# Eight heads' powers in five full chunks of keys, and values placed on these rows by transfers inside SBUF

## The chip, the cores and the metric

One Trainium2 chip, all 8 cores. The 32 sequences are split four to a core, and every core runs the same program on its own sequences. The metric is the device time of the slowest core, in microseconds (us). A core has TensorE (PE in the profile, PEld for its weight loads), VectorE (DVE), ScalarE (ACT), GpSimd (POOL) and SyncE (SP), which here only issues transfers.

## What is computed

Eight layers follow one another on a stream x of shape 32 x 128 tokens x 128, each added to the stream: attention x0, a tree network, attention x1, a mixture of experts, slot attention, a gated network, a third attention and a mixing layer. The change is in x0 and x1. Both are attention of 16 heads of 8 dimensions, from 128 tokens to 77 context keys, without a mask in x0, clipped and masked in x1:

```python
score = jnp.einsum('bhqd,bhkd->bhqk', q, k) / jnp.sqrt(jnp.float32(HEAD_DIM))
weights = jax.nn.softmax(score, axis=-1)
attn = jnp.einsum('bhqk,bhkd->bhqd', weights, v)
attn = attn.transpose(0, 2, 1, 3).reshape(B, S, EMB)
return _linear(attn, Wo, bo)
```

## The kernel before

The program is a list of phases (Start, x0, tree, x1, experts, ...). Each phase writes each engine's instructions by hand, in order, and engines meet on semaphores only. `HeadsAttention` is x0 (run 0) and x1 (run 1, `follows`); `HeadsContext` holds a layer's keys and values; both layers share the buffers of `HeadsBuffers`.

The work of an attention is cut into eight **units**: unit i is sequence j = i // 2 and half a set of heads, i % 2, so 8 heads. A unit goes through these steps:

- scores (L643): two products on PE (an f32 product shows as two instructions) into two PSUM banks;
- softmax: in x0, DVE takes the largest (L677) and subtracts it (L679). In x1, DVE clips and masks (L665) and takes the largest (L670), and POOL subtracts (L686), or DVE (L674) in the first and the last unit;
- exps (L844): ACT writes the 8 x 77 powers into rows padded to 96 a head;
- for each group g of four heads (4 x 96 = 384 = 3 chunks of 128): three PE transposes (`turn_powers`, L766), one ACT copy of 384 columns out of PSUM (`take_powers`, L852), three products of 36 columns (`sum_values`, L780), one for each chunk, against values that lie on the same padded rows, with a column of ones for each head that gives the divisor;
- after both halves of a sequence: ACT copies the sums (L860), DVE divides (L900, L903).

On PE unit i is in this order: turn (i,0), scores of unit i+2, turn (i,1), sum (i,0), side work, sum (i,1). On ACT: copy (i,0), copy (i,1), exps of i+1, then side work. After unit 5 the order is written out: turns and sums of units 6 and 7 alternate, and the transpose of the next layer's input (L275) stands ahead of sum (7,0).

The values are made in PSUM by PE (`make_v`, L469) with keys on the partitions, and are put on padded rows in nine pieces, each a copy of some partitions and one head in four, 128 columns wide: in x0 all nine by ACT (L507), four after the queries of the first pair of sequences and five after the transposed input of the second, just ahead of the first exps; in x1, whose context is made as side work of x0, five by ACT at i = 2 and four by DVE (L516) at i = 3. The padded tensor is zeroed and given its ones by memsets ahead of that (L425, L437): by DVE for x0, by POOL for x1.

SP issues all loads at the start, in order; nothing makes it wait between them.

```python
        for i in range(self.UNITS - 2):
            turn_powers(i, 0)
            if i + 2 < self.UNITS:
                self.scores(pe, i + 2)
            ...
            turn_powers(i, 1)
            sum_values(i, 0)
            ...
            self.aside.aside(pe, "tensor", i)
            sum_values(i, 1)
```

Of the kernel before, what the change touches and what calls it, by code (L numbers as in the profile page):

```python
# [27 lines left out]
SEQS = ALL_SEQS // CORES  # L28
# [298 lines left out]
class Start(Phase):  # L327
# [5 lines left out]
    def sync(self, sp):  # L333
# [11 lines left out]
        self.x1.load_mask(sp)  # L345
        chip.w["tree_out"].load(sp)
# [5 lines left out]
        chip.w["mix"].load(sp)  # L352

# [15 lines left out]
    def gpsimd(self, pool):  # L369
# [4 lines left out]
        self.attention.fill(pool)  # L374
        pool.wait_ge(chip.consts_set, 3)
# [3 lines left out]
class HeadsContext:  # L379
# [15 lines left out]

    MOVED = [(0, 0, 0, 96, 0), (0, 1, 96, 128, 0), (1, 1, 0, 32, 32), (1, 1, 32, 64, 64),
# [3 lines left out]
    def __init__(self, chip, name, k_bank, v_bank, b_bank, by_scalar, clipped):  # L400
        self.chip, self.name, self.clipped = chip, name, clipped
        self.by_scalar = by_scalar
        self.v_parts = 2 + (by_scalar < len(self.MOVED))
# [5 lines left out]
        self.v = sb(f"{name}_v", [128, SEQS, QUADS, self.CHUNKS, self.WIDTH])  # L409
        self.bias = sb(f"{name}_bias", [128, DIM])  # L410
        self.filled, self.k_made, self.k_ready, self.own_ready, self.v_made, self.v_ready = (
            sem(f"{name}_{t}") for t in ("filled", "k_made", "k_ready", "own_ready", "v_made",
                                         "v_ready"))
# [13 lines left out]
    def fill(self, instructions, engine):  # L427

        self.fill_zeros(instructions)
        self.fill_ones(instructions, engine)  # L430
# [51 lines left out]
    def take_bias(self, dve):  # L482
        dve.wait_ge(self.v_made, 2)
# [4 lines left out]
    def piece(self, at):  # L488
# [5 lines left out]
                    "p (b g h d) -> p b g h d", b=SEQS, g=QUADS, h=QUAD)[:, :, :, h])  # L494
# [6 lines left out]
    def take_v_by_act(self, act, first=0, last=None):  # L501
        last = self.by_scalar if last is None else last
# [5 lines left out]
        if last == self.by_scalar:  # L508
            done.then_inc(self.v_ready, 1)

    def take_v(self, dve):
        dve.wait_ge(self.v_ready, 1)
        self.wait_v(dve)
        for at in range(self.by_scalar, len(self.MOVED)):
            out, made = self.piece(at)
            last = self.chip.nc.vector.tensor_copy(out, made)  # L516
        last.then_inc(self.v_ready, 1)
# [12 lines left out]
    def aside(self, engine, what, i):  # L530
# [4 lines left out]
        elif what == "tensor" and i == 4:  # L535
# [2228 lines left out]
```

## Time and profile before

| | |
|---|---|
| median of 3 runs | 218.85 us (217.83 to 218.85) |
| profiled execution | 217.56 us |
| its span, slowest core | 215.7 us (core 5); the eight cores 213.6 to 215.7 |
| attention x0 on that core | from the start to about 40 us |
| attention x1 on that core | about 75 to 110 us |
| PE busy, share of the span | 92% |

The span runs from the first to the last instruction of a core; the profiled execution's own time is 1.9 us more. Times of instructions are us from the span's start. A busy PE is not a PE at its peak, since its instructions are pipelined; what an instruction costs in a row of them is better read from the chain of waits, which counts each stretch of time once.

### The profile page before, as it was taken

The page shows a single profiled execution, that of the slowest core. Times are in us where ns is not written, and L with a number is a line of the kernel's source. Part 1 is how long each engine was busy: PE and PEld are TensorE (multiplying, and loading weights), DVE is VectorE, ACT ScalarE, POOL GpSimd, SP SyncE. Part 2 cuts the span into 40 slices and gives each one's busy share as a digit, 9 for nine tenths or more (in the row PEclk, how much of TensorE's full clock was granted, in tenths as well). Part 3 has the DMA queues.
Part 4 walks back from the last instruction along what each step waited for, and adds up shares of the span by engine and source line. Part 5 has one row for each costly group of instructions (what it writes and reads, how often), then busy time and mean ns, then how long its engine had stood idle before and what let it go on. Part 6 is the DMA issues. An engine that isn't in the chain of part 4 may idle for free.

```text
span 215.6 us, 3654 instructions; the slowest of 8 cores (213.6 to 215.7 us)
## 1 busy us (share of the span) xinstructions
PE 198.8 (92%) x1205; PEld 157.3 (73%) x1205; DVE 147.3 (68%) x520; ACT 110.6 (51%) x291; POOL 46.9 (22%) x84
## 2 busy tenths in 40 slices
PE   8859999899999898999997999999999998999993
PEld 5538988778887676788985666787877785557773
DVE  5498488287778778795768866466667768587743
ACT  2546666654435743554757761465566660181332
POOL 5292401010001024534101001120302113372020
PEclk9999999999999998899999999999999999999999
DMA  5999600000000000000000000000000000000001
GB/s 105 287 298 335 223 3 0 3 0 0 3 0 2 0 0 3 2 0 2 3 0 2 3 0 0 0 0 3 0 2 2 3 0 0 0 2 3 0 0 49
DMA packets 3066, 7.19 MB, mean 33 GB/s; under 512 B 283, under 2 KB 2075, under 8 KB 2664
## 3 DMA queue, kind: packets, MB, share of 16 engines
q1 hardware_dynamic: 3048, 6.97, 10.7%
q8 instruction: 9, 0.15, 0.3%
q14 instruction: 9, 0.07, 0.1%
HBM read 6.71 MB, written 0.26 MB: 32 GB/s over the span
## 4 chain that ended last, share of the span: by engine, by line
PE 63%; DVE 21%; ACT 7%; issue 5%; POOL 3%; POOLq 0%; DVEq 0%; ACTq 0%
PE bank L780 7%; PE bank L643 6%; PE bank L1028 5%; PE bank L1009 5%; PE bank L229 5%; PE bank L766 4%; PE bank L1384 4%; ACT slots_powers L1855 2%; PE bank L1354 2%; PE bank L2103 2%; PE bank L275 2%; DVE xn L266 2%; PE bank L1718 2%; DVE ln_stats L243 1%; POOL ln_rstd L258 1%
## 5 line engine op out<-in xcount | busy, mean ns | idle before, releaser
L258 POOL TENSOR_TENSOR ln_rstd<-ln_shifted_var,minus_half 128x2 f32<-128x2 f32 x16 | 11.2, 702 | 89.1 <-DVE ln_shifted_var L252 87.6
L229 PE MATMUL bank<-idle 128*128 128x256 bf16 x187 | 26.1, 291 | 1.0 <-POOL rms_eps L373 1.0
L780 PEld LDWEIGHTS bank<-x_v,head_powersT 128*128 128x128 f32 x192 | 24.1, 192 | 1.0 <-issue 0.3
L780 PE MATMUL bank<-x_v,head_powersT 128*128 128x36 f32 x192 | 24.7, 270 | 0.0
L229 PEld LDWEIGHTS bank<-idle 128*128 128x128 bf16 x187 | 19.4, 105 | 5.2 <-POOL rms_eps L373 1.0
L852 ACT COPY head_powersT<-bank 128x384 f32<-128x384 f32 x32 | 15.1, 479 | 15.5 <-PE bank L766 15.2
L643 PE MATMUL bank<-x_own_kT,head_qT 128*128 128x308 f32 x64 | 20.5, 445 | 1.6 <-DVE head_qT L728 1.4
L1080 ACT ACTIVATE wide<-bank,w_tree_in 128x256 f32<-128x256 f32 (+1 forms) x32 | 13.6, 471 | 14.6 <-DVE tree_decide L1114 14.6
L766 PE MATMUL bank<-w_first,head_powers 128*128 128x128 f32 x96 | 16.5, 288 | 2.5 <-ACT head_powers L844 1.8
L1009 PE MATMUL bank<-xnT,w_tree_in 128*128 128x256 f32 (+1 forms) x64 | 17.3, 385 | 0.3 <-ACT wide L1080 0.2
L766 PEld LDWEIGHTS bank<-w_first,head_powers 128*128 128x128 f32 x96 | 12.2, 154 | 5.9 <-ACT head_powers L844 2.5
L1028 PE MATMUL bank<-wide,w_tree_out 128*128 128x256 f32 (+1 forms) x64 | 16.3, 379 | 0.0
L1125 DVE SCALAR_TENSOR_TENSOR wide<-bank,w_tree_in,wide 128x256 f32<-128x256 f32 (+1 forms) x32 | 14.0, 479 | 1.4 <-PE bank L1019 0.8
L643 PEld LDWEIGHTS bank<-x_own_kT,head_qT 128*128 128x128 f32 x64 | 11.5, 199 | 4.6 <-issue 2.1
L266 DVE TENSOR_SCALAR xn<-x_stream,ln_mean_var,ln_rstd 128x128 f32<-128x128 f32 x32 | 11.3, 394 | 4.2 <-POOL ln_rstd L258 4.2
L1009 PEld LDWEIGHTS bank<-xnT,w_tree_in 128*128 128x128 f32 (+1 forms) x64 | 11.4, 189 | 2.8 <-ACT wide L1080 1.5
L844 ACT ACTIVATE head_powers<-head_below 128x616 f32<-128x616 f32 x16 | 11.6, 726 | 2.9 <-POOL head_below L686 2.3
L1028 PEld LDWEIGHTS bank<-wide,w_tree_out 128*128 128x128 f32 (+1 forms) x64 | 11.0, 190 | 1.1
L1114 DVE TENSOR_SCALAR tree_decide<-bank,w_tree_in 128x256 bf16<-128x256 f32 x16 | 7.7, 482 | 5.8 <-PE bank L1009 5.8
L275 PE MATMUL bank<-w_first,xn 128*128 128x128 f32 x32 | 6.7, 292 | 4.4 <-DVE xn L266 4.3
L665 DVE SCALAR_TENSOR_TENSOR head_below<-bank,x_limit 128x308 f32<-128x308 f32 x16 | 6.9, 470 | 5.0 <-PE bank L643 4.9
L1384 PE MATMUL bank<-wide,w_moe 128*128 128x256 f32 x36 | 9.8, 394 | 0.3 <-DVE wide L1510 0.3
(263 smaller groups left out, 408.7 us busy)
## 6 DMA issues: line engine op xcount, KB each, us to landing
w_moe<-in_moe SPq DMA_DIRECT2D x1, 1184.0 KB, 17.0
w_tree_in<-in_tree_in SPq DMA_DIRECT2D x1, 1029.0 KB, 9.9
w_tree_out<-in_tree_out SPq DMA_DIRECT2D x1, 1024.0 KB, 13.8
w_gated<-in_gated SPq DMA_DIRECT2D x1, 584.0 KB, 17.7
w_slots<-in_slots SPq DMA_DIRECT2D x1, 580.0 KB, 14.6
w_masks<-in_masks SPq DMA_DIRECT2D x1, 335.8 KB, 11.0
w_x<-in_x SPq DMA_DIRECT2D x1, 323.5 KB, 6.7
x_stream<-in_x SPq DMA_DIRECT2D x2, 128.0 KB, 4.0
```

The lines of the kernel that those rows point to most:

```text
L229: self.nc.tensor.matmul(self.bank[:, bank, cols(0)], self.idle[:, :], self.idle[:, 0:1].broadcast_to([128, PAIR * TOK]), start=True, stop= ...
L258: self.nc.gpsimd.tensor_tensor(out=self.rstd[:, seqs(g)], in0=self.shifted[:, seqs(g)], in1=self.minus_half[:, seqs(g)], op=ALU.pow).then_ ...
L266: last = self.nc.vector.tensor_scalar(self.xn[:, j, :], self.x[:, j, :], self.mean_var[:, j, 0:1], self.rstd[:, j:j + 1], ALU.subtract, AL ...
L643: last = chip.nc.tensor.matmul(chip.bank[:, self.SCORES + quad, 0:QUAD * KEYS], buf.qT[:, quad, seq(j)], self.context.own_kT[:, j, :, :] . ...
L766: last = nc.tensor.transpose(bank[:, self.TURNED + g, c * TOK:(c + 1) * TOK], padded[:, at:at + 128], chip.ident[:, :])
L780: last = nc.tensor.matmul(bank[:, self.SUMS, self.WIDTH * part:self.WIDTH * (part + 1)], buf.powersT[:, part, c * TOK:(c + 1) * TOK], self ...
L852: nc.scalar.copy(buf.powersT[:, q % QUADS, :], bank[:, self.TURNED + g, 0:self.CHUNKS * TOK])\
L1009: nc.tensor.matmul(bank[0:m, self.IN + k % self.IN_BANKS, cols(0)], w_in[:, at:at + m], chip.xnT[:, cols(g)], start=True, stop=True)\
L1028: nc.tensor.matmul(bank[:, self.OUT[g], cols(0)], w_out[0:m, t, c, :], self.masked[0:m, k % self.BUFFERS, cols(g)], start=(k % self.PER == ...
L1080: nc.scalar.activation(self.act_of[0:m, k % self.BUFFERS, cols(g)], bank[0:m, self.IN + k % self.IN_BANKS, cols(0)], ACT.Silu, bias=b_in[0 ...
L1125: nc.vector.scalar_tensor_tensor(out=self.masked[0:m, k % self.BUFFERS, cols(g)], in0=bank[0:m, self.COUNT + c, cols(0)], scalar=target[0: ...
L1384: nc.tensor.matmul(bank[:, self.OUT[g], cols(0)], w["w_down"][:, k, :], self.units[:, k, cols(g)], start=(n == 0), stop=(n == self.C - 1))\
```

## The change

- Powers: exps writes the 8 heads' 77 powers one after another (616 columns) instead of at a pitch of 96. They make five chunks, four of 128 and one of 104. Group 0 turns, copies and sums chunks 0 to 2, group 1 chunks 3 and 4, so that ACT's second copy has 256 columns.
- Sums: a chunk now holds parts of two or three heads, and its product is 18 or 27 columns wide and is added to what other chunks gave. A product of zeros over all 144 columns opens the bank once for each sequence.
- Values: ACT copies them once, 77 partitions x 512, into `natural`. SP then issues twelve transfers inside SBUF for each layer, of 1 to 77 rows of 288 bytes, that put each head's part of each chunk on its rows in `placed_v`. POOL zeroes `placed_v` and sets the ones in `natural` ahead of that (`clear`).
- x0 keeps the padded form for its first sequence (units 0 and 1), with nine pieces of 32 columns after ACT's copy into `natural`; its units 2 to 7 take the new form, and the first of them waits for the transfers. All units of x1 take the new form.
- SP's x0 transfers stand between the load of x1's mask and that of the tree's second matrix, and wait for ACT's copy. Those of x1 stand behind the last load.
- DVE's four pieces of x1 are gone; the bias product and its DVE addition move from i = 4 to i = 3.

```diff
@@ Start.sync
         self.x1.load_mask(sp)
+        self.x0.place_v(sp)
         chip.w["tree_out"].load(sp)
...
         chip.w["mix"].load(sp)
+        self.x1.place_v(sp)
@@ Start.gpsimd
         self.attention.fill(pool)
+        self.x0.clear(nc.gpsimd)
         pool.wait_ge(chip.consts_set, 3)
         chip.power(pool, 0, 0)
@@ HeadsContext
+    ROWS = HEADS // 2 * KEYS
+    SLOTS = [(0, 2), (2, 5), (5, 7), (7, 10), (10, 12)]
+    LOWEST = [0, 1, 3, 4, 6]
+    TURNS = [(0, 1, 2), (3, 4)]
...
+        if padded:
+            self.v = sb(f"{name}_v", [128, padded, QUADS, self.CHUNKS, self.WIDTH])
+        self.natural = sb(f"{name}_natural", [KEYS, HEADS // 2, 2 * SEQS, HEAD_DIM + 1])
+        self.placed_v = sb(f"{name}_placed_v", [128, self.SLOTS[-1][1], 2 * SEQS, HEAD_DIM + 1])
...
+    def clear(self, instructions):
+        instructions.memset(self.placed_v[:, :, :, :].rearrange("p s b d -> p (s b d)"), 0.0)\
+            .then_inc(self.cleared, 1)
+        instructions.memset(self.natural[:, :, :, HEAD_DIM], 1.0).then_inc(self.cleared, 1)
...
+    def take_natural(self, act):
+        act.wait_ge(self.v_made, 1)
+        done = self.chip.nc.scalar.copy(
+            self.natural[:, :, :, 0:HEAD_DIM],
+            self.chip.bank[0:KEYS, self.v_bank, :].rearrange("p (b h d) -> p h b d", b=2 * SEQS,
+                                                             h=HEADS // 2))
+        done.then_inc(self.v_ready, 1)
...
+    def place_v(self, sp):
+        sp.wait_ge(self.cleared, self.clears)
+        sp.wait_ge(self.v_ready, 1)
+        for c, (first, last) in enumerate(self.SLOTS):
+            for slot in range(first, last):
+                h = self.LOWEST[c] + slot - first
+                lo, hi = max(h * KEYS, 128 * c), min((h + 1) * KEYS, 128 * (c + 1))
+                sp.dma_start(self.placed_v[lo - 128 * c:hi - 128 * c, slot, :, :],
+                             self.natural[lo - h * KEYS:hi - h * KEYS, h, :, :])\
+                    .then_inc(self.placed, 16)
@@ HeadsContext.aside
-        elif what == "tensor" and i == 4:
+        elif what == "tensor" and i == 3:
             self.make_bias(engine)
...
-            self.take_v_by_act(engine)
+            self.take_natural(engine)
         elif what == "vector" and i == 3:
-            self.take_v(engine)
+            self.take_bias(engine)
         elif what == "vector" and i == 4:
-            self.take_bias(engine)
             self.limits(engine)
@@ HeadsAttention.tensor, turn_powers
+            if i // 2 >= self.context.padded:
+                for at, c in enumerate(self.context.TURNS[g]):
+                    m = self.context.rows(c)
+                    last = nc.tensor.transpose(bank[0:m, self.TURNED + g, at * TOK:(at + 1) * TOK],
+                                               powers[:, 128 * c:128 * c + m], chip.ident[:, :])
+                last.then_inc(self.buf.powers_turned, 1)
+                return
@@ HeadsAttention.tensor, sum_values
+                if j == self.context.padded:
+                    self.context.wait_placed(pe)
...
+            if j >= self.context.padded:
+                if part == 0:
+                    nc.tensor.matmul(bank[:, self.SUMS, 0:QUADS * self.WIDTH], chip.idle[:, :],
+                                     chip.idle[:, 0:1].broadcast_to([128, QUADS * self.WIDTH]),
+                                     start=True, stop=False)
+                for at, c in enumerate(self.context.TURNS[g]):
...
+                        start=False, stop=(half == 1 and c == 4))
@@ HeadsAttention.scalar, take_powers
+            size = self.CHUNKS * TOK
+            if i // 2 >= self.context.padded:
+                size = len(self.context.TURNS[g]) * TOK
@@ HeadsAttention.scalar
-            self.context.take_v_by_act(act, 0, 4)
+            self.context.take_natural(act)
+            self.context.take_padded(act, 0, 4)
             chip.take_turned(act, self.p, 1, self.turn_bank(1))
-            self.context.take_v_by_act(act, 4)
+            self.context.take_padded(act, 4, 9)
@@ build
-        x0_context = HeadsContext(chip, "x0", 0, 4, 6, 9, False)
-        x1_context = HeadsContext(chip, "x1", TURN[1], TURN[1], TURN[1], 5, True)
+        x0_context = HeadsContext(chip, "x0", 0, 4, 6, 1, False, buffers, 4)
+        x1_context = HeadsContext(chip, "x1", TURN[1], TURN[1], TURN[1], 0, True,
+                                  buffers, 6)
```

## Rows read from the trace of the kernel before

**Rows 1.** The page's busy time by engine: us, share of the span, instructions.

```profile
PE 198.8 (92%) x1205; PEld 157.3 (73%) x1205; DVE 147.3 (68%) x520; ACT 110.6 (51%) x291; POOL 46.9 (22%) x84
```

**Rows 2.** Chain of waits, core 5, unit 3 of x0: start, us, what.

```profile
26.19 0.36 PE bank L766 x3
26.55 1.04 PE bank L643 x4
...
27.91 1.43 PE bank L780 x12
```

**Rows 3.** Timeline, ACT in the same unit: start, us, engine, line, operation.

```profile
27.95 0.48 ACT L852 COPY head_powersT<-bank 128x384 f32<-128x384 f32 x1 [0.34 <-PE bank L766]
28.33 0.73 ACT L844 ACTIVATE head_powers<-head_below 128x616 f32<-128x616 f32 x1
```

**Rows 4.** Timeline, x1 from unit 1 to unit 4 on core 5.

```profile
88.50 0.80 DVE L670 TENSOR_REDUCE head_largest<-head_below 128x8 f32<-128x616 f32 x1
...
89.33 0.99 DVE L728 TENSOR_SCALAR head_qT<-bank,w_x 32x256 f32<-32x256 f32 x2
...
97.28 0.31 PEld L766 LDWEIGHTS bank<-w_first,head_powers 128*128 128x128 f32 x3 [0.72 <-ACT head_powers L844]
```

**Rows 5.** Windows in x1, core 5, then core 0: PE, PEld, DVE, ACT, POOL, clock, DMA.

```profile
84.60:88.00 3.40, 3.39 (x11) 2.58 (x11) 1.24 (x4) 0.69 (x2) 1.22 (x1) 0.50 0.02 5
...
84.40:86.40 2.00, 1.93 (x13) 1.61 (x13) 1.22 (x3) 0.75 (x3) 0.98 (x1) 1.00 0.03 8
```

**Rows 6.** Timeline around the first exps of x0.

```profile
12.91 0.37 ACT L282 COPY xnT<-bank 128x256 f32<-128x256 f32 x1 [2.64 <-PE bank L275]
13.24 0.80 DVE L679 TENSOR_TENSOR head_below<-bank,head_largest 128x616 f32<-128x616 f32 x1
13.31 1.40 ACT L507 COPY x_v<-bank 64x128 f32<-64x128 f32 x5
...
14.73 0.72 ACT L844 ACTIVATE head_powers<-head_below 128x616 f32<-128x616 f32 x1
```

**Rows 7.** Chain of waits, sum (2,0) of x0.

```profile
24.08 0.59 PE bank L780 x6
```

**Rows 8.** Timeline, three products of the zero operand on PE in x1.

```profile
104.80 0.49 PE L229 MATMUL bank<-idle 128*128 128x256 bf16 x3
```

**Rows 9.** Timeline at the end of x0: last softmax, and ACT's table load.

```profile
34.82 0.80 DVE L679 TENSOR_TENSOR head_below<-bank,head_largest 128x616 f32<-128x616 f32 x1
...
39.96 1.28 ACT L223 ACT_TABLE_LOAD   x1
```

**Rows 10.** Timeline at the end of x1: last softmax, last copy of sums.

```profile
102.06 0.86 DVE L665 SCALAR_TENSOR_TENSOR head_below<-bank,x_limit 128x308 f32<-128x308 f32 x2 [1.46 <-PE bank L643]
...
109.72 0.28 ACT L860 COPY head_raw<-bank 128x144 f32<-128x144 f32 x1 [0.49 <-PE bank L780]
```

**Rows 11.** Timeline: two issues of SP, ACT's first four pieces, PE's sum (2,0).

```profile
0.73 0.43 SPq L335 DMA_DIRECT2D x_stream<-in_x  x1
...
6.35 0.85 SPq L347 DMA_DIRECT2D ctx<-in_ctx  x1
...
9.15 1.12 ACT L507 COPY x_v<-bank 96x128 f32<-96x128 f32 x4
...
23.80 0.75 PEld L780 LDWEIGHTS bank<-x_v,head_powersT 128*128 128x128 f32 x6
```

**Rows 12.** DMA issues: what, engine, count, KB each, median us to landing.

```profile
x_mask<-in_mask SPq DMA_DIRECT2D x1, 154.0 KB, 11.6
...
out<-x_stream SPq DMA_DIRECT2D x2, 128.0 KB, 1.9
```

**Rows 13.** Timeline, POOL: the first power, the memset of x1's padded values.

```profile
3.96 0.69 POOL L258 TENSOR_TENSOR ln_rstd<-ln_shifted_var,minus_half 128x2 f32<-128x2 f32 x1 [0.94 <-DVE ln_shifted_var L252]
...
12.90 1.54 POOL L425 MEMSET x_v<- 128x1728 f32 x1
```

**Rows 14.** Chain of waits, PE at the start of the span.

```profile
0.98 5.72 PE bank L229 x28
```

More of the change, by code:

```diff
@@ L398, with __init__ @@
              (2, 3, 96, 128, 64)]
-    def __init__(self, chip, name, k_bank, v_bank, b_bank, by_scalar, clipped):
+    def __init__(self, chip, name, k_bank, v_bank, b_bank, padded, clipped,
+                 buffers, clears):
         self.chip, self.name, self.clipped = chip, name, clipped
-        self.by_scalar = by_scalar
-        self.v_parts = 2 + (by_scalar < len(self.MOVED))
+        self.padded = padded
+        self.cleared, self.clears = buffers.filled, clears
         self.k_bank, self.v_bank, self.b_bank = k_bank, v_bank, b_bank
@@ L482, in take_bias @@
     def take_bias(self, dve):
+        dve.wait_ge(self.v_ready, 1)
         dve.wait_ge(self.v_made, 2)
@@ L499, in wait_v, with take_padded @@
         engine.wait_ge(self.v_made, 1)
-    def take_v_by_act(self, act, first=0, last=None):
-        last = self.by_scalar if last is None else last
+    def take_natural(self, act):
[5 more added lines that the diff above has]
+        done.then_inc(self.v_ready, 1)
+    def take_padded(self, act, first, last):
         if first == 0:
@@ L507, in take_v_by_act, with wait_placed, rows @@
             done = self.chip.nc.scalar.copy(out, made)
-        if last == self.by_scalar:
+        if last == len(self.MOVED):
             done.then_inc(self.v_ready, 1)
[L511 to L517, printed above, removed]
+    def place_v(self, sp):
[8 more added lines that the diff above has]
+                    .then_inc(self.placed, 16)
+    def wait_placed(self, pe):
+        pe.wait_ge(self.placed, 16 * self.SLOTS[-1][1])
+    def rows(self, c):
+        return min(128, self.ROWS - 128 * c)
     def limits(self, dve):
@@ L776, in sum_values @@
                     pe.wait_ge(self.buf.sums_taken, self.seq(j))
+                if j == self.context.padded:
+                    self.context.wait_placed(pe)
             pe.wait_ge(self.buf.powersT_ready, 2 * self.unit(i) + g + 1)
             part = 2 * half + g
+            if j >= self.context.padded:
[4 more added lines that the diff above has]
+                for at, c in enumerate(self.context.TURNS[g]):
+                    first, after = self.context.SLOTS[c]
+                    m, to = self.context.rows(c), 2 * self.WIDTH * half
+                    to += self.context.LOWEST[c] * (HEAD_DIM + 1)
+                    last = nc.tensor.matmul(
+                        bank[:, self.SUMS, to:to + (after - first) * (HEAD_DIM + 1)].rearrange(
+                            "p (h d) -> p h d", d=HEAD_DIM + 1),
+                        buf.powersT[0:m, part, at * TOK:(at + 1) * TOK],
+                        self.context.placed_v[0:m, first:after, 2 * j + half, :],
+                        start=False, stop=(half == 1 and c == 4))
+                last.then_inc(self.buf.heads_summed, 1)
+                return
             for c in range(self.CHUNKS):
@@ L843, in exps @@
                 act.wait_ge(self.buf.powers_turned, 2 * self.unit(i - 1))
-            nc.scalar.activation(buf.powers[:, i % 2, :, 0:KEYS], buf.below[:, i % 2, :, :],
+            if i // 2 < self.context.padded:
+                powers = buf.powers[:, i % 2, :, 0:KEYS]
+            else:
+                powers = buf.powers[:, i % 2, :, :].rearrange("p h k -> p (h k)")
+                powers = powers[:, 0:HEADS // 2 * KEYS].rearrange("p (h k) -> p h k", k=KEYS)
+            nc.scalar.activation(powers, buf.below[:, i % 2, :, :],
                                  ACT.Exp, scale=self.SCALE).then_inc(self.buf.powers_ready, 1)
@@ L851, in take_powers @@
                 act.wait_ge(self.buf.heads_summed, count - QUADS + 1)
-            nc.scalar.copy(buf.powersT[:, q % QUADS, :],
-                           bank[:, self.TURNED + g, 0:self.CHUNKS * TOK])\
+            size = self.CHUNKS * TOK
+            if i // 2 >= self.context.padded:
+                size = len(self.context.TURNS[g]) * TOK
+            nc.scalar.copy(buf.powersT[:, q % QUADS, 0:size], bank[:, self.TURNED + g, 0:size])\
                 .then_inc(self.buf.powersT_ready, 1)
@@ L947, in gpsimd @@
                 self.context.own(pool, j)
-            self.aside.fill(self.chip.nc.gpsimd, pool)
+            self.aside.clear(self.chip.nc.gpsimd)
             self.moe.clear(pool)
```

19 lines of the change are left out of this document (9 added, 10 removed).

## The prediction

> **What bounds the kernel now.** I read the page's busy shares first: PE is busy for 92% of the span, every other engine for 68% or less [rows 1], so PE is the engine to look at, but the share doesn't say which wait ends a stage. For that I took the chain of waits through one unit in the middle of x0. Turn, scores, turn and two sums follow one another there on PE alone: 0.36, 1.04, about a third, and 1.43 us, so that a unit takes 3.15 us, from 26.19 to 29.34 [rows 2]. Then ACT's timeline of the same unit, to see how much room PE has. The copy of the second group starts at 27.95 and the exps at 28.33, which end at 29.06 [rows 3], 0.28 before the chain's next turn. So x0 has two loops of nearly one length: PE's, and that of ACT, which goes through PE's turns (turn (i,1), copy, exps, turn (i+1,0)). What shortens only one of them gains at most 0.28 a unit.
>
> x1 is different. From unit 3's softmax DVE works without a break: the largest ends at 89.30 and the queries follow at 89.33 [rows 4], then other side work and the softmax of unit 4, and at 97.28 PE has waited 0.72 for the exps that hang on it [rows 4]. Only from there is PE the chain. Last, the windows: on core 5, the slowest, the granted clock is 0.50 between 84.6 and 88.0, and its 11 products take 3.4 us; core 0 does 13 in 2.0 at 1.00 [rows 5].
>
> **The change, part by part.**
>
> *The start of x0.* Before the first exps ACT takes the transposed input until 13.28 and then five pieces of 128 columns, 1.40 in all, 0.28 each [rows 6]. The exps start at 14.73, though DVE's softmax is done at 14.04 [rows 6]: ACT's pieces are the path. They shrink to 32 columns. From 256 to 384 columns a copy grows from 0.37 to 0.48 [rows 6, 3], 0.11 for 128 columns, so 96 columns fewer give 0.08, and a piece takes 0.20. Five save 0.40. Bounds: nothing, if a short piece costs as much as a long one, and 0.67, where the softmax becomes the path (14.71 less 14.04). I take **0.40**. The new copy into the natural layout is 512 columns, 0.48 + 0.11 = 0.59, ahead of the first four pieces at 9.15 [rows 11]; those took until 10.27 and ACT then idled 2.64 [rows 6], so it is free.
>
> *Units 2 to 5 of x0.* PE loses one turn of three, 0.36 / 3 = 0.12 [rows 2], and one product of six instructions' three, 2 x 0.59 / 6 = 0.20 [rows 7]: 0.32. Narrower products (18 or 27 columns for 36) I cost at nothing, between 0 and a gain of half of the 0.20 a product. The opening product of zeros comes on PE's path once in two units. Three of 256 columns take 0.49 [rows 8], 0.16 each, and by columns 144 take 0.09; bounds 0.09 and 0.16; I take 0.09. ACT's loop loses the same turn, 0.12, and 128 columns of the second copy, 0.11: 0.23. So a unit gets shorter by 0.23 where ACT ends last and up to 0.32 where PE does. I take 0.25, and 0.23 for unit 2, which carries the values of x1 as side work on PE and an opening product (0.32 - 0.09). Bias product and addition move one unit earlier: PE's 0.3 of it moves into a unit whose second sum waits for ACT's copy anyway. DVE's addition now waits for it ahead of a division, which needs a sum that PE does later still. So the move costs nothing, and 0.3 if it meets no gap. DVE's four pieces fall away from an engine that isn't on this path.
>
> *The end of x0.* The exps of unit 7 wait for its softmax, which ends at 35.62 [rows 9] and hangs on its scores, and these stand on PE behind units 2 to 4 only. So this point moves by 0.40 + 0.23 + 0.25 + 0.25 = 1.13. From there the path lies on PE again, up to the transpose of the next input: one turn less (0.12), one product less (0.20), one opening product (0.09): 0.23. What sum (7,1) saves is hidden by ACT's table load, 1.28 from 39.96 [rows 9], which stands ahead of the copy of these sums. **x0: 1.36.**
>
> *x1.* Units 0 to 3 give nothing: DVE's stretch [rows 4] starts from the scores of unit 3, which stand on PE behind a turn (1,0) of three chunks as before. PE only waits longer at 97.28. From unit 4 on both loops count: one ACT-bound unit, 0.23, lies ahead of the scores of unit 7, whose softmax starts as soon as PE is done, at 102.06 with 1.46 idle [rows 10], and leads to the last transpose. After that sum (7,1) saves 0.20 ahead of ACT's last copy of sums, which waits for PE [rows 10]. **x1: 0.43**, with bounds 0.2 (this sum alone) and 0.6.
>
> *POOL.* It clears half as many elements (864 against 1728 in 1.54 [rows 13]) for x0, 0.77, and 64 ones, 0.06 at the same rate, ahead of the first power. That had 0.94 idle before it [rows 13], so 0.83 fits. Without that cover, PE is still busy with its 28 first products until 6.70 [rows 14], over a microsecond after the normalised input can be there.
>
> *SP and its transfers.* SP now waits for ACT's copy, at 9.15 + 0.59 = 9.74, and issues twelve transfers. One issue takes 0.43 with an empty queue and 0.85 in the middle of the loads [rows 11]: 5.2 to 10.2 for twelve, and 1.9 to land, as the output's store does at the end [rows 12]. The values are there between 16.8 and 21.8; I take 19, since the loads still run at first. The mask's load just ahead of them, issued before 6.35, is there by 18 at the latest [rows 11, 12]. PE asks for the values in sum (2,0), at 23.80 [rows 11], now 0.40 and a turn of 0.12 earlier, 23.3. So the new wait on PE, with all of PE's work queued behind it, costs nothing. The loads behind are issued up to 14 us later, by about 20 for the tree's second matrix. At 11.6 to land [rows 12] it is there by 32, and the tree starts behind the table load at 39.96 [rows 9]. x1's twelve stand last and are wanted only in x1. The Trainium skill, page DMA: Bandwidth & Descriptors, section Rules for kernel authors, speaks against this part: it tells to coalesce many small transfers, since one under 64 KB is mostly overhead. Each of these has at most 77 rows of 288 bytes, 22 KB. What that would make of the sum is the third rival.
>
> **The sum.** 0.40 + 0.73 + 0.23 in x0 and 0.43 in x1 make 1.8 us, and what follows is moved as a whole. Against the profiled execution's own 217.56 (span 215.7 and 1.9 around it) that is 215.8; against the median of the runs, 1.3 higher, it is 217.05. The four executions lie two by two near 217.7 and at 218.85; from their mean, 218.27, I get **216.5 us**. About 0.5%, 1.1 us, is what a measurement of this kernel can tell from no change.
>
> **The rivals.**
>
> *The gain is hidden* (0.14). If ACT's short instructions cost nearly what long ones do, its loop loses only the turn, and waits between engines eat that. For it: the loops differ by 0.28 only. Against: ACT's 256 and 384 columns do differ. What is left is half of 0.40, and the sums at both ends, some 0.5: 217.8.
>
> *The clock* (0.07 against, 0.06 for). On core 5 the clock fell after a stretch of x1 in which PE waits for softmax and normalised input, and the slow stretch cost 3.4 - 2.0 = 1.4 [rows 5]. Core 0 has the same work and no fall. The change takes a turn and a product from PE just ahead of it. A second fall on the slowest core gives back 1.4 of the 1.8: 217.9. No fall on any core gives 215.1. The Trainium skill, page TensorE: Matmul & The Clock Gate, section Part 1: The HAM clock gate, has the slow clock as the default that activity lifts; by that, less work on PE makes a fall likelier.
>
> *The transfers come late* (0.09), which ends slower. If the twelve are served one after another, each with its 1.9 [rows 12], the last lands at 9.74 + 22.8 = 32.5, PE stands 9.2 in sum (2,0), and 9.2 - 1.8 = 7.4 is lost: 225.7. It decides from 23.3 on; at 25.1 the gain is gone. Against it: SP issued the loads without waiting for one to land, up to 0.85 apart, while a landing took 11.6 [rows 11, 12].
>
> **How the numbers follow.** The forecast has 0.64. Faster by over 0.5% is the forecast and no fall of the clock, 0.70. Within 0.5% are the hidden gain and the second fall, 0.21. Slower is the late transfers, 0.09. The range reaches down to 214.9: the upper bounds of all terms together (0.67, 0.32 a unit, 0.6 in x1) make about 2.6 off the profiled time. Up it reaches to 218.4, the hidden gain off the higher pair of executions. It leaves out the late transfers and the ends of the clock's case.
>
> **What would show it.** Right: ACT's pieces of x0 near 0.20 and the first exps near 14.3; units of x0 near 2.9 with PE waiting for the exps; the second copies at 0.37; the transfers landed before PE's sum (2,0), with no wait there; the table load near 38.6; PE's wait ahead of unit 4 of x1 longer than 0.72; the last copy of sums in x1 about 1.8 earlier. Wrong: a wait for the transfers on PE; units of x0 still 3.1; a slow clock in x0, or twice in x1; products on 104 rows that cost more than 0.10 an instruction.

## The result and the profile after

The change made the kernel slower: 222.36 us median (221.96 to 226.35) against 218.38 us (217.83 to 218.85) measured beside it, a ratio of 1.0182, 95% interval [1.0149, 1.0215]. Forecast were 216.5 us and a range up to 218.4. The profiled execution took 222.48 us. Ratios, here and below, leave out executions in which one die (cores 0 to 3 or 4 to 7) ran over 1% longer than the other at a lower clock, or which lie over 1.5% above their kernel's fastest (here the 226.35, and in the run with work put back 227.64 and 227.73); medians and ranges are of all executions.

The chain of waits of the profiled execution after, core 5, units 2 and 3 of x0 and the end of unit 4 (start, us, what), answers to [rows 2]:

```profile
22.13 0.36 PE bank L804 x3
22.49 1.04 PE bank L680 x4
23.53 0.22 PE bank L804 x2
23.75 0.06 PE bank L828
23.81 0.62 PE bank L835 x6
...
25.73 0.37 PE bank L804 x3
26.11 1.04 PE bank L680 x4
27.14 0.22 PE bank L804 x2
27.36 0.58 PE bank L835 x6
27.94 0.32 PE bank L495 x2
28.25 0.35 PE bank L835 x4
28.61 0.38 PE bank L804 x3
...
31.38 0.49 PE bank L804 x3
```

Unit 3 goes from 25.73 to 28.61, 2.88 us where it had 3.15, with two turns for three in its second group, and with the bias product (L495, 0.32) that moved into it from unit 4. Units 3 and 4 together, to the turn at 31.38, take 5.65; before they took 6.36, from 26.19 [rows 2] to this line of the chain of before:

```profile
32.55 0.36 PE bank L766 x3
```

The product of zeros (L828) is 0.06 of the chain. No wait for the transfers stands in front of sum (2,0) at 23.75. In the middle of x0 the change does what it should.

The timeline of the same core, ACT, then SP's issues, then PE in x1 (start, us, engine, line, operation), answers to [rows 4, 6, 9 to 11]:

```profile
9.43 0.58 ACT L521 COPY x_natural<-bank 77x512 f32<-77x512 f32 x1
...
13.14 0.37 ACT L282 COPY xnT<-bank 128x256 f32<-128x256 f32 x1 [2.47 <-PE bank L275]
13.54 0.94 ACT L533 COPY x_v<-bank 64x32 f32<-64x32 f32 x5
14.51 0.72 ACT L913 ACTIVATE head_powers<-head_below 128x616 f32<-128x616 f32 x1
...
23.79 0.37 ACT L924 COPY head_powersT<-bank 128x256 f32<-128x256 f32 x1 [0.55 <-PE bank L804]
...
38.54 1.28 ACT L223 ACT_TABLE_LOAD   x1
...
109.73 0.28 ACT L931 COPY head_raw<-bank 128x144 f32<-128x144 f32 x1 [0.52 <-PE bank L835]
...
10.11 9.58 SPq L545 DMA_DIRECT2D x_placed_v<-x_natural  x12
...
26.07 9.92 SPq L545 DMA_DIRECT2D x_placed_v<-x_natural  x12
...
91.95 1.24 PE L835 MATMUL bank<-x_placed_v,head_powersT 128*128 128x18 f32 x10
94.47 0.55 PE L804 MATMUL bank<-w_first,head_powers 128*128 128x128 f32 x3 [1.28 <-ACT head_powers L913]
94.86 1.78 PE L680 MATMUL bank<-x_own_kT,head_qT 128*128 128x308 f32 x4
...
96.98 2.25 PE L835 MATMUL bank<-x_placed_v,head_powersT 128*128 128x18 f32 x10
...
107.39 0.44 PE L275 MATMUL bank<-w_first,xn 128*128 128x128 f32 x2 [0.51 <-DVE xn L266]
```

x0's table load starts at 38.54, 1.42 us ahead of before [rows 9]. The first turn of unit 4 of x1 starts at 94.47, 2.81 ahead of 97.28 [rows 4]: these 1.42, and the fall of the clock that this core had before at 84.6 [rows 5] and has not here. The five products of the sums (ten instructions in the row) take 1.24 us ahead of that turn and 2.25 behind it. At the last copy of sums, 109.73 against 109.72 [rows 10], the whole lead is gone.

The windows of core 5, then of core 1, the slowest (from, to, length; busy time and instructions of PE, PEld, DVE, ACT, POOL; granted clock; DMA share, GB/s), say why:

```profile
94.00:96.00 2.00, 1.52 (x7) 1.18 (x8) 0.77 (x2) 1.07 (x3) 1.22 (x1) 0.84 0.00 0
96.00:98.00 2.00, 2.00 (x11) 1.64 (x9) 1.29 (x3) 0.90 (x2) 0.00 (x0) 0.50 0.00 0
98.00:100.00 2.00, 2.00 (x10) 2.00 (x11) 0.37 (x1) 0.18 (x2) 1.22 (x1) 0.50 0.02 4
...
38.00:40.00 2.00, 2.00 (x19) 2.00 (x19) 0.32 (x2) 1.32 (x3) 0.00 (x0) 0.86 0.00 0
40.00:42.00 2.00, 2.00 (x7) 1.61 (x7) 0.84 (x3) 1.08 (x3) 0.00 (x0) 0.50 0.00 0
```

The granted clock falls to 0.50, the 1.2 GHz level, and PE is "busy" for all of each slow window while it does about half the work (the same ten instructions in 2.25 us that took 1.24). Core 1 falls at the end of x0 as well, right behind a stretch in which PE is busy throughout. The slowest core's busy share is 92%, as before [rows 1]; this share can't show the loss.

```profile
PE 202.9 (92%) x1170; PEld 160.4 (73%) x1170; DVE 144.6 (66%) x516; ACT 108.1 (49%) x288; POOL 46.3 (21%) x80
...
PEclk9969999589999999985958999999999999999999
```

The page of after (busy time; granted clock in 40 slices) has PE with 35 instructions fewer than before [rows 1] and 4.1 us more busy time. Windows of 2 us over all cores, counted, give the table below: how many of the eight cores see their clock fall at which place. Falls near 12 us, in the start of x0, on one core before and on two after, are not counted.

| kernel | us | ratio to before | end of x0, 36 to 46 us | x1, 82 to 92 | unit 4 of x1, from 94 | end of x1, from 104 |
|---|---|---|---|---|---|---|
| before | 218.38 | 1 | 0 | 2 | 0 | 0 |
| after | 222.36 | 1.0182 [1.0149, 1.0215] | 5 | 4 | 8 | 8 |

### The profile page after: what moved, and what is told of

Read it like the earlier page. It is cut to its first block, busy times and chain, and to the rows that moved or that the text cites. A ratio compares the mean times of both kernels' runs of the same rounds, so it can differ in the third digit from the quotient of the medians.

```text
span 220.7 us, 3598 instructions; the slowest of 8 cores (216.0 to 220.7 us)
## 1 busy us (share of the span) xinstructions
PE 202.9 (92%) x1170; PEld 160.4 (73%) x1170; DVE 144.6 (66%) x516; ACT 108.1 (49%) x288; POOL 46.3 (21%) x80
## 4 chain that ended last, share of the span: by engine, by line
PE 65%; DVE 19%; issue 6%; ACT 5%; POOL 3%; POOLq 0%; DVEq 0%; ACTq 0%
PE bank L680 7%; PE bank L1081 6%; PE bank L1100 6%; PE bank L835 4%; PE bank L229 4%; PE bank L1456 4%; PE bank L1426 4%; PE bank L804 2%; ACT slots_powers L1927 2%; PE bank L275 2%; DVE xn L266 2%; PE bank L2175 2%; POOL ln_rstd L258 2%; DVE head_below L702 2%; PE bank L1790 2%
## 5 line engine op out<-in xcount | busy, mean ns | idle before, releaser
L680 PE MATMUL bank<-x_own_kT,head_qT 128*128 128x308 f32 x64 | 22.3, 477 | 2.1 <-DVE head_qT L765 1.3
L924 ACT COPY head_powersT<-bank 128x384 f32<-128x384 f32 (+1 forms) x32 | 13.7, 434 | 17.1 <-PE bank L804 13.7
L835 PEld LDWEIGHTS bank<-x_placed_v,head_powersT 128*128 128x128 f32 (+1 forms) x140 | 19.4, 209 | 0.2
L835 PE MATMUL bank<-x_placed_v,head_powersT 128*128 128x27 f32 (+2 forms) x140 | 19.5, 273 | 0.0
L1081 PE MATMUL bank<-xnT,w_tree_in 128*128 128x256 f32 (+1 forms) x64 | 19.0, 422 | 0.0
L680 PEld LDWEIGHTS bank<-x_own_kT,head_qT 128*128 128x128 f32 x64 | 12.3, 213 | 5.5 <-issue 2.6
L804 PE MATMUL bank<-w_first,head_powers 128*128 128x128 f32 (+1 forms) x70 | 12.9, 292 | 2.6 <-ACT head_powers L913 1.5
L1081 PEld LDWEIGHTS bank<-xnT,w_tree_in 128*128 128x128 f32 (+1 forms) x64 | 12.9, 214 | 2.3 <-ACT wide L1152 0.7
L804 PEld LDWEIGHTS bank<-w_first,head_powers 128*128 128x128 f32 (+1 forms) x70 | 8.9, 155 | 5.3 <-ACT head_powers L913 2.8
L1426 PE MATMUL bank<-xnT,w_moe 128*128 128x256 f32 x36 | 12.0, 461 | 0.0
```

What stands on the lines that cost most here:

```text
L680: last = chip.nc.tensor.matmul(chip.bank[:, self.SCORES + quad, 0:QUAD * KEYS], buf.qT[:, quad, seq(j)], self.context.own_kT[:, j, :, :] . ...
L804: last = nc.tensor.transpose(bank[0:m, self.TURNED + g, at * TOK:(at + 1) * TOK], powers[:, 128 * c:128 * c + m], chip.ident[:, :])
L835: last = nc.tensor.matmul(bank[:, self.SUMS, to:to + (after - first) * (HEAD_DIM + 1)].rearrange("p (h d) -> p h d", d=HEAD_DIM + 1), buf. ...
L924: nc.scalar.copy(buf.powersT[:, q % QUADS, 0:size], bank[:, self.TURNED + g, 0:size])\
L1081: nc.tensor.matmul(bank[0:m, self.IN + k % self.IN_BANKS, cols(0)], w_in[:, at:at + m], chip.xnT[:, cols(g)], start=True, stop=True)\
L1426: nc.tensor.matmul(bank[:, self.up_bank(m), cols(0)], w["w_up"][:, self.order[n], :], chip.xnT[:, cols(g)], start=True, stop=True).then_in ...
```

## The experiments

The theory after this: the change takes streamed columns (the columns that a product sends through PE) and work from PE, so that PE waits longer and streams less, and the clock falls. Rivals: the waits alone do it, the columns alone do it, or the transfers do. Each kernel is timed against the kernel before on the same chip; the counts of falls are those of its profiled execution, in the order of the table above.

**Waits filled.** After, with 21 products of the zero operand in five waits; one of them:

```diff
+            if i == 4 and self.follows:
+                pe.wait_ge(self.scores_taken, 5)
+                chip.keep_clock(pe, 6, self.SCORES)
             turn_powers(i, 0)
```

> The changed kernel with 21 extra products of the zero operand (256 columns of bf16 each, about 0.11 us at the full clock) in the five places where TensorE now waits longer than before: x0 ahead of turn (7,0) 3, x1 ahead of the transpose of the second pair 4, ahead of the scores of unit 4 3, ahead of turn (4,0) 6, ahead of the next layer's transpose 5. Theory of the gaps (work was taken from TensorE where another engine ends the wait, the waits grew by about 2.3 us and the clock falls behind them): the falls near 38, 83, 96 and 109 us go away on most cores and the time is 216 to 218. Theory of the columns (the narrower products stream too little, whatever the gaps): most falls stay, 220 to 223. Theory of the transfers (the new transfers and the later loads are at fault, the clock only a companion): 221 to 223.

215.93 us, ratio 0.9866 [0.9814, 0.9918]; falls 3, 2, 0, 0. With the narrow products as they are, filling the waits makes the change faster than before.

**Columns widened, waits left.** After, every new product streaming its columns three times, and the product of zeros three times as wide:

```diff
-                        self.context.placed_v[0:m, first:after, 2 * j + half, :],
+                        bc(self.context.placed_v[0:m, first:after, 2 * j + half, :], 1, 3),
```

> The changed kernel with each product of a sum streaming its columns three times (54 or 81 instead of 18 or 27), the second and third into unused columns of the bank, and the product of zeros three times as wide. A product is bound by its weight load, so nothing should take longer but the product of zeros, 0.12 us a sequence. Theory of the gaps: the waits are as long as in the changed kernel, the falls stay, 220.5 to 223. Theory of the columns: more columns stream in the sums than before the change, the falls go away, 216.5 to 218.

216.23 us, ratio 0.9891 [0.9851, 0.9932]; falls 0, 3, 0, 0. The timeline of PE on core 5:

```profile
93.86 1.27 PE L837 MATMUL bank<-x_placed_v,head_powersT 128*128 128x54 f32 x10
96.33 0.55 PE L804 MATMUL bank<-w_first,head_powers 128*128 128x128 f32 x3 [1.20 <-ACT head_powers L915]
96.72 1.20 PE L680 MATMUL bank<-x_own_kT,head_qT 128*128 128x308 f32 x4
```

The wait is still 1.20 us, and the scores behind it take 1.20, not 1.78: the clock holds. The five products (ten instructions) of 54 and 81 columns take 1.27 us; of 18 and 27 they took 1.24. The columns cost next to nothing.

**Work put back.** After, with a sixth turn and a sixth product of 36 columns, into unused columns, in each new unit:

```diff
+                if g == 1:
+                    nc.tensor.transpose(bank[:, self.TURNED + g, 2 * TOK:3 * TOK],
+                                        powers[:, 0:128], chip.ident[:, :])
```

> The changed kernel with a sixth turn and a sixth product of 36 columns put back into each unit of the new form, into unused columns, so that TensorE has as much work as before; placement, transfers, copies of 256 columns and the product of zeros stay. Gaps and columns both: the falls go away on most cores, 217.5 to 219, near the kernel before. Transfers: 222 to 224, since the work comes on top.

222.88 us (the profiled execution) and 224.13 against 218.31, the median of all four 225.88; falls 0, 3, 6, 7. The theory of gaps and columns missed, and 222.88 lies where the transfers were expected; but the two runs above have all the transfers and end below the kernel before, so the transfers don't make the loss. The work takes the falls of x0's end away but not those of x1, where PE's wait in unit 4 is still 0.86 us (core 5) and the other products are still narrow, and it costs its own time: from the first exps to x0's table load 25.39 us pass on a core without a fall there, where the kernel after takes 24.03.

**Less work, no transfers.** Before, one turn, one product and 128 copied columns left out in the units that the change shortens; nothing of the new layout:

```diff
+    def chunks(self, i, g):
+        return (0, 2) if g == 1 and (self.follows or i >= 2) else (0, 1, 2)
```

> The kernel before with one of six turns, one of six products and 128 columns of ScalarE's second copy left out in the units that the change touches (one chunk of keys of four heads is not summed, and another is used in place of one that is); no transfers, no placement, no product of zeros, products still 36 columns wide. Gaps: the waits grow as in the changed kernel, the clock falls at the same places, 220.5 to 223. Columns: products are as wide as ever, columns a unit fall by a sixth instead of by 30%, fewer falls, 217 to 220. Transfers: no transfers, so no loss, 216 to 217.5.

220.35 us, ratio 1.0085 [1.0062, 1.0109]; falls 0, 4, 5, 4. Less work, a slower kernel, and no transfer in it: the transfers aren't needed for the loss. The wait in unit 4 is 1.26 us (1.28 after), with products 36 columns wide; no core falls at the end of x0. The time lies between the ranges of gaps and columns and decides between them no more than the falls do: both were changed.

**Before, widened.** The same widening (108 columns for 36) on the kernel before:

> The kernel before with every product of the sums streaming its 36 columns three times (108), the copies going into unused columns of the bank; turns, copies, transfers of the padded form untouched. This asks whether what the wide products give has anything to do with the change. Theory (the change made the falls, by taking columns and waiting from PE): before has one fall on two of eight cores only, so there is little to cure: 216.8 to 218.4, at most the 1.4 us of its one slow stretch (rows 5), and the widened kernel after (216.23) stays ahead of it by 0.8 or more. Rival (the kernel had a clock loss all along and the change has no gain of its own): this run comes to 216.2 or below, equal to the widened kernel after.

217.65 us, ratio 0.997 [0.9946, 0.9994]; falls 0 everywhere in the table. Before had little to cure, as the theory said.

**Columns exactly restored.** After, its products streamed twice, 216 columns in two groups as before:

```diff
+                        bc(self.context.placed_v[0:m, first:after, 2 * j + half, :], 1, 2),
```

> The kernel after with its products of the sums streamed twice (36 and 54 columns for 18 and 27) and the zero product 288 columns wide: the five products of a group pair then stream 216 columns, exactly what the six of before streamed. Columns decide: the falls at the end of x0 and in unit 4 of x1 go on most cores, 215.8 to 217.5. Rival (the long waits decide, and three times was needed to outweigh them): falls stay on four or more cores in x1, 218 to 221.

219.41 us, ratio 1.0034 [1.0008, 1.006]; falls 0, 5, 6, 3. My theory missed and the rival's number came: with the columns of before, x0's end is cured and unit 4 is not; PE still waits 1.22 to 1.27 us there.

**The zero product alone.** After, only the product that opens the bank widened to 432 columns:

> The kernel after with only its zero product widened (432 bf16 columns for 144, once in two units); the products of the sums stay 18 and 27 columns wide. It splits the earlier run in which both were widened. Theory (the columns of the sums decide): nothing is cured, falls in x1 on six or more cores, 221 to 223. Rival (the zero product, a bf16 product of its own kind, did it): 216 to 218.

222.5 us, ratio 1.0185 [1.0148, 1.0222]; falls 4, 5, 7, 8, as after. It was the sums.

**Both cures.** After, widened three times and with the 21 products:

> The kernel after with both cures: products streamed three times and 21 short products in five waits. If the two cure the same falls, little is added: 215.0 to 216.2, with at most one fall per core (the start, or 82 to 88 us). If each leaves falls that the other takes: 214.0 to 215.0. If the added products cost PE time of their own: 216.3 or more.

215.66 us, ratio 0.9867 [0.9834, 0.99]; falls 0 everywhere in the table, but three cores at 12 us, in the start of x0. Each cure leaves falls that the other takes; the time shows no difference to either alone beyond their intervals.

**One wait filled.** After, the six products of unit 4 alone, as in the first diff:

> The kernel after with six short products of the zero operand in one wait only, PE's longest of x1, 1.28 us ahead of the first turn of unit 4; sums stay narrow. Theory (each slow stretch has its own wait ahead of it): the fall at 94 to 97 us goes on most cores and with it some of those at 108 (whose wait is a DVE made late by the slow unit), those at the end of x0 and at 82 to 88 stay: 218 to 220.5. Rival (narrow products keep the clock falling wherever PE waits, a filled wait only shifts the place): falls between 94 and 118 on six or more cores all the same, 221 to 223.

219.42 us, ratio 1.0061 [1.0037, 1.0085]; falls 2, 7, 0, 8. The fall of unit 4 goes with its wait, which is 0.5 to 0.6 us now; the others have places of their own, and those near 108, of which some were expected to go, stay on all eight cores.

**Widened in x1 alone.**

```diff
+                    times = 3 if self.follows else 1
```

> The kernel after with the sums streamed three times in x1 alone; in x0 they stay 18 and 27 columns wide. It shows what x0's falls cost. Theory: x1 is without a fall from 94 us on, x0's end keeps one on three to six cores, and the slowest core carries it: 217.2 to 219. Rival (the tree behind x0 has slack, so x0's falls cost nothing): 215.8 to 216.6, as with all sums widened (216.23).

215.94 us, ratio 0.9896 [0.9853, 0.9938]; falls 3, 2, 0, 0. The theory missed and the rival's number came: x0's falls cost the chip nothing to be measured. They do cost their own cores time: from x0's table load to the last copy of sums 67.97 or 67.98 us pass on cores 1, 3 and 7, without a fall in that stretch, 68.4 on cores 0 and 4 with a fall at x0's end, and 69.48 on core 6, where it lasts longer. But these cores end at 213.6 and 213.7 us. Core 2, whose clock fell near 12 and at 84 and which takes 69.28 for the same stretch, ends last at 214.7, and falls at these two places come with all sums widened too.

**A longer wait alone.** Before, one copy by ACT ahead of the exps of unit 4 of x1:

```diff
+            if i == 4 and self.follows:
+                nc.scalar.copy(chip.slack[:, :, :], bc(chip.ident[:, :], 1, 4))
             nc.scalar.activation(buf.powers[:, i % 2, :, 0:KEYS], buf.below[:, i % 2, :, :],
```

> The kernel before with nothing but one copy of 512 columns by ACT (about 0.6 us) ahead of the exps of unit 4 of x1, so that PE's wait there grows from 0.61 to about 1.2 us, as in the kernel after, while its work stays that of before. If a longer wait is enough for the fall: falls at 95 to 104 us on four or more cores, 219.5 to 222. If the fall needs less streamed work as well: at most two cores fall there, and the copy costs its own 0.2 to 0.6: 218.5 to 219.1.

221.37 us, ratio 1.0154 [1.0114, 1.0194]; falls 0, 3, 8, 2. Timeline of core 5, ACT's added copy and PE behind it, then the windows there:

```profile
95.31 0.62 ACT L846 COPY slack<-w_first 128x512 f32<-128x512 f32 x1 [0.74 <-POOL head_below L687]
...
96.60 0.55 PE L767 MATMUL bank<-w_first,head_powers 128*128 128x128 f32 x3 [1.13 <-ACT head_powers L847]
96.99 1.74 PE L644 MATMUL bank<-x_own_kT,head_qT 128*128 128x308 f32 x4
```

```profile
96.00:98.00 2.00, 1.40 (x6) 1.09 (x7) 0.55 (x2) 1.19 (x3) 0.88 (x1) 0.88 0.00 0
98.00:100.00 2.00, 2.00 (x10) 1.71 (x8) 1.20 (x3) 0.60 (x2) 0.00 (x0) 0.50 0.00 0
```

One copy of 0.62 us costs the kernel 3.2 us. With all work of before, the longer wait alone (1.06 to 1.17 us by core, for 0.60 or 0.61) makes all eight cores fall in unit 4.

**All cures, and the start.** After, with both cures and eight more products ahead of the second input transpose:

```diff
             self.scores(pe, 0)
+            chip.keep_clock(pe, 8, self.turn_bank(1))
             chip.turn(pe, self.p, 1, self.turn_bank(1))
```

> The kernel after with wide sums, the 21 short products of the earlier run, and eight more in the wait of 1.72 us ahead of the second input transpose at the start of x0, where three of eight cores still fell between 12 and 15.5 us in the run with both cures. If that fall sets the slowest core: no fall on any core, 214.5 to 215.3. If it costs nothing in the end: 215.4 to 216.0, as without the eight. If the eight delay the transpose: 216.1 or more.

214.75 us (214.59 to 215.05), ratio 0.985 [0.9817, 0.9883]: the fastest of all, and no core's clock falls anywhere in its span. Its timeline on core 5, ACT's table load behind x0 and last copy of sums, and PE's first turn of unit 4:

```profile
38.25 1.28 ACT L223 ACT_TABLE_LOAD   x1
...
106.22 0.28 ACT L946 COPY head_raw<-bank 128x144 f32<-128x144 f32 x1 [0.28 <-PE bank L837]
...
94.18 0.55 PE L804 MATMUL bank<-w_first,head_powers 128*128 128x128 f32 x3 [0.58 <-ACT head_powers L928]
```

From the load to the copy 67.97 us pass. In the kernel before, on core 0, whose clock never falls, it was 68.39 (timeline of before, with PE's wait in unit 4 below):

```profile
39.82 1.28 ACT L223 ACT_TABLE_LOAD   x1
...
108.21 0.28 ACT L860 COPY head_raw<-bank 128x144 f32<-128x144 f32 x1 [0.49 <-PE bank L780]
...
95.78 0.55 PE L766 MATMUL bank<-w_first,head_powers 128*128 128x128 f32 x3 [0.61 <-ACT head_powers L844]
```

**Narrow products alone.** Before, with two of three products cut to 9 columns, and all waits, turns and copies kept:

```diff
+                lo, hi = ((0, 36), (18, 27), (27, 36))[c]
```

> The kernel before with two of a group's three products cut from 36 to 9 columns, so that two groups stream 108 columns and not 216, as in the kernel after, with the number of turns, products and copies of before. It leaves out part of the values of the second and third head of each group. If narrow products are enough for the falls: falls from 94 us on in four or more cores, 219.5 to 222. If they need the longer waits as well: at most three cores fall there, 217.6 to 219.

223.53 us, ratio 1.0258 [1.0222, 1.0294]; falls 5, 5, 0, 4. None of the cut columns is saved time: from the first exps to x0's table load 25.2 us pass on every core, as on all but one core before. And yet the kernel loses more than by the whole change and more than was expected. The windows of core 0 at the end of x0, this run's two, then the same two of before, show the fall behind a stretch that differs neither in PE's busy time nor in its instructions, but in the columns of the products:

```profile
38.00:40.00 2.00, 2.00 (x21) 2.00 (x21) 0.49 (x2) 1.15 (x4) 0.00 (x0) 1.00 0.03 8
40.00:42.00 2.00, 2.00 (x10) 1.82 (x10) 0.40 (x2) 1.52 (x3) 0.00 (x0) 0.51 0.00 0
...
38.00:40.00 2.00, 2.00 (x21) 2.00 (x20) 0.45 (x2) 1.14 (x4) 0.00 (x0) 1.00 0.03 8
40.00:42.00 2.00, 1.60 (x10) 1.15 (x9) 0.45 (x2) 1.48 (x3) 0.00 (x0) 1.00 0.00 0
```

On core 3 the clock falls at 86 and comes back only behind 99 (windows), and so it does on core 4; the 0 in the count from 94 hides these two, which are slow through the whole of unit 4:

```profile
86.00:88.00 2.00, 2.00 (x9) 1.53 (x7) 0.77 (x2) 0.30 (x2) 1.22 (x1) 0.51 0.03 8
...
96.00:98.00 2.00, 2.00 (x10) 1.82 (x10) 0.00 (x0) 0.40 (x1) 0.85 (x1) 0.50 0.00 0
98.00:100.00 2.00, 2.00 (x9) 1.36 (x7) 0.35 (x1) 0.08 (x1) 0.00 (x0) 0.57 0.00 0
```

On core 1, where it had not fallen, PE's wait in unit 4 stayed 0.63 us and no fall followed there.

**A longer wait and wide products.** Before, with ACT's added copy and 108 columns for 36:

> The kernel before with the late exps of unit 4 (one copy more of 512 columns by ACT, which alone made 221.37) and its products streamed three times (108 columns for 36). If streamed columns outweigh the wait here too: no fall from 94 us on, 217.6 to 218.6, the widened kernel before (217.65) and the copy's 0.2 to 0.6. If the wait of 1.2 us decides whatever streams around it: falls there on four or more cores, 220 to 222.

217.88 us, ratio 0.9979 [0.9959, 0.9998]; falls 0 everywhere in the table. Streamed columns outweigh the wait on this kernel as well.

**Before with every cure.**

> The kernel before with every cure of the fastest run (products streamed three times, 21 short products in five waits, eight in the wait at the start). It gives the worth of the change at a held clock, against the kernel after with the same cures (214.75). If the prediction's sum of 1.8 us holds where no clock falls: 216.3 to 216.9. If the change has no worth of its own and the cures made all of it: 214.5 to 215.3.

217.12 us, ratio 0.995 [0.9931, 0.9969]; no falls ahead of the last 1.2 us of the span. It lies 2.37 above the kernel after with the same cures, and 0.2 above the higher expectation: the cures cost before some time of its own. In unit 4 of x1, where PE had waited 0.61, the six products take 0.83 and the turn follows them without a wait. The timeline of core 5:

```profile
40.18 1.28 ACT L223 ACT_TABLE_LOAD   x1
...
109.10 0.28 ACT L875 COPY head_raw<-bank 128x144 f32<-128x144 f32 x1 [0.55 <-PE bank L782]
```

That is 68.92 us, 0.53 more than the 68.39 of before. x0 takes more as well, 27.30 from the second input copy (12.88) to the table load for 27.05 of before, 0.25. 2.37 less both leaves 1.6, an estimate only: it rests on two medians taken on two chips, each known to some 0.2 to 0.3%, 0.4 to 0.7 us. The change has a worth of its own at a held clock; how much is better read from rows, below.

## Why the prediction was wrong

**Near: what the edits save.** The five pieces took 0.94, 0.19 each for 0.20; the new second copy took 0.37; the opening product 0.06 for 0.09. x0's table load came 1.42 earlier for 1.36, but that so near a number came is luck, since errors cancel in it. On this core everything stood 0.23 later from the first input copy on (7.19 for 6.96). That is not the change: POOL had 0.17 idle left ahead of the first power, and the first copies of the eight cores scatter from 6.0 to 7.0 us before and from 6.0 to 7.3 after. Counted from the second input copy (12.91 [rows 6], then 13.14) the way to the table load fell from 27.05 to 25.40, by 1.65, and by as much on the other cores without a fall there. Of this 0.45 came at the first exps for 0.40, and units 3 and 4 lost 0.71 for 0.50. The forecast had ACT's loop as the longer one in these units. The sign that it named, PE waiting for the exps, didn't come: the turn at 28.61 follows the last sum at once. The move of the bias product was costed at nothing; unit 4, which it left, lost 0.44 and not 0.25.

In x1, 68.39 less 67.97 is 0.42 for the 0.43 forecast, once no clock falls. With the 1.65 that is 2.07 at a held clock for the forecast's 1.8. In the run with every cure, where the wider product of zeros costs x0 some time (24.17 from the first exps to the load where it alone is widened, for 24.03), it is 1.51 (25.54 from the copy at 12.71 to the load) and 0.42.

**Right: the transfers.** SP issued the twelve in 9.58 us, within the 5.2 to 10.2, the last by 19.69, 4.1 us ahead of sum (2,0), which didn't wait on any core. The rival of late transfers, the only one that ended slower, didn't come.

**Wrong: "Narrower products (18 or 27 columns for 36) I cost at nothing, between 0 and a gain".** The lower bound lay on the wrong side. At unchanged waits narrow products alone cost 2.6% (223.53); they make the falls at the end of x0, which came in five cores there and after, and in none of the kernels in which the products of x0 had the old columns or more.

**Wrong: "PE only waits longer at 97.28".** The mechanism was seen, and the wait came as 1.28 us in PE's row, where core 0 of before has 0.61; its price was set to nothing because PE was off the chain there. A wait of 1.13 alone cost 1.5%, with a fall in unit 4 on all eight cores. The added copy's own time is little of that: with wide products the same kernel took 217.88, and 217.65 without the copy.

**Wrong in size: the clock as a rival.** It was named, with the right sign, and priced at one more fall of 1.4 us on one core. It came at four places, in all eight cores at two of them; on core 5 the slow clock behind 94.47 ate a lead of 2.81. That core 5 fell before and core 0 did not at the same work [rows 5] was left as a matter of one core. The runs read otherwise: the kernel before stood so near to the fall that one copy of ACT brought all eight cores down in unit 4, and fewer columns brought each core down at one place at least. The Trainium skill, page TensorE: Matmul & The Clock Gate, section Part 1: The HAM clock gate, has the slow clock as what activity lifts. The runs agree: less work on PE made the fall likelier (220.35 with one turn and one product less in a unit). The Trainium skill, page TensorE: Matmul & The Clock Gate, section HAM oscillation — how this bites in real kernels, lays the falls of its kernel to PE's waits for a transfer. In this case the measurement decides: the wait is for ACT, at 1.13 us it did it (221.37), and narrower products did it at unchanged waits (223.53).

Open: why a fall at x0's end costs its core less than one in x1 (0.5 on two cores and 1.5 on a third, against 1.3 on core 2 of the run widened in x1 alone), and why the kernel with work put back keeps falls in x1 on six and seven cores when its wait in unit 4 is shorter than after. No run splits the loss of the kernel after between the longer wait and the narrower products. Each alone brings the clock down on the kernel before (221.37, 223.53). After, either cure holds it in unit 4: filling the wait (219.42, no fall there), or more columns than before had (216.23); exactly as many left falls there on six cores (219.41).

## What to carry to other kernels

Where TensorE is close to the fall of its clock, work that costs no time there, such as columns beyond the needed ones or products inside a wait, can hold the clock: before narrowing a product or shortening what stands ahead of a wait, look at the granted clock on every core, not at the busy share, and treat a fall on two cores of eight as a warning for all. A shortening that costs nothing on the chain should be paired with something that holds the clock: repeated columns into unused ones of the same bank cost 0.03 us in five products here, and turned a loss of 1.8% into a gain of 1.1%. Then compare both kernels with the clock held, as what an edit saves and what it does to the clock are two questions.

## What was not expected of the hardware

- The duration of these products hardly depends on their columns: five (ten instructions) of 18 and 27 took 1.24 us, five of 54 and 81 took 1.22 to 1.27.
- Fewer columns at the same instructions made a kernel 2.6% slower, and more columns made the kernel after 2.8% faster (216.23 of 222.36).
- One copy of 0.62 us on ACT cost 3.2 us of the kernel's time.
- A small transfer inside SBUF took SP about 0.80 us to issue (9.58 for twelve), and all 24 stayed hidden: PE waited for none of them.
